# Attention with a mixture of experts: the first batch's expert choice, one part's layer norm terms, and the order of the units' transposes

**Trace summary.** The page is one execution under the profiler, slowest core; times in us unless marked ns, Lnnn a source line. Parts: engine busy times, 40 slices in busy tenths (PEclk is TensorE's granted clock), DMA queues, the critical chain, the costliest instruction groups (busy, mean ns, idle before and its releaser), DMA issues.

```text
span 956.6 us, 18939 instructions
## 1 busy us (share of the span) xinstructions
PE 917.3 (96%) x7530; PEld 903.9 (94%) x7530; DVE 672.5 (70%) x891; ACT 629.5 (66%) x784; POOL 709.3 (74%) x424
## 2 busy tenths in 40 slices
PE   5898999899999999999999999999999999999988
PEld 5798898888999999999999999999999999999987
DVE  7677875434777777777777767777777676767787
ACT  2664355456676767677767777677767676767675
POOL 2677700071469898989898989898989898989853
PEclk9899999999999999999999999999999999999999
DMA  9776547774011010101010101010101010100101
GB/s 309 270 258 215 178 135 217 204 228 149 12 34 58 10 62 6 62 12 57 16 53 22 50 23 45 23 46 23 45 28 40 28 40 29 39 29 17 34 12 56
DMA packets 53864, 75.95 MB, mean 79 GB/s; under 512 B 6033, under 2 KB 35218, under 8 KB 53394
## 3 DMA queue, kind: packets, MB, share of 16 engines
q1 hardware_dynamic: 41728, 47.72, 16.6%
q0 software_dynamic: 6144, 16.79, 5.6%
q10 hardware_dynamic: 5906, 10.24, 2.9%
HBM read 39.60 MB, written 35.13 MB: 78 GB/s over the span
## 4 chain that ended last, share of the span: by engine, by line
POOL 46%; PE 23%; issue 19%; DVE 5%; ACT 4%; DMA 3%; SPq 0%; POOLq 0%; ACTq 0%; DVEq 0%
POOL p_lo L1315 25%; POOL ring L1307 15%; PE ps_s L747 7%; POOL yg L1299 6%; PE ps_y L816 3%; PE ps_o L1123 2%; PE ps_o L1125 2%; PE ps_o L1124 2%; DMA expert_out_scratch<-y_sb 1%; PE ps_v L458 1%; DMA x_all<-in_x 1%; PE ps_t L804 1%; PE ps_v L445 1%; ACT x_all L211 1%; PE ps_r L471 1%
## 5 line engine op out<-in xcount | busy, mean ns | idle before, releaser
L1315 POOL TENSOR_TENSOR p_lo<-ring,p_hi 128x1024 fp32r<-128x1024 f32 x118 | 283.7, 2404 | 90.9 <-ACT p_hi L1196 90.9
L747 PE MATMUL ps_s<-xq_hi,k_hi 128*128 128x256 f32 x1008 | 285.6, 283 | 1.9 <-issue 1.7
L747 PE MATMUL ps_s<-xq_lo,k_hi 128*128 128x256 f32 x1008 | 284.5, 282 | 0.0
L747 PE MATMUL ps_s<-xq_hi,k_lo 128*128 128x256 f32 x1008 | 284.5, 282 | 0.0
L1123 PE MATMUL ps_o<-vals,p_hi 128*128 128x258 f32 x960 | 273.0, 284 | 5.6 <-POOL p_lo L1315 3.5
L1307 POOL TENSOR_TENSOR ring<-ring,top_z 128x1024 f32<-128x1024 f32 x112 | 271.1, 2420 | 1.0
L1125 PE MATMUL ps_o<-vals,p_lo 128*128 128x258 f32 x960 | 271.0, 282 | 0.0
L1124 PE MATMUL ps_o<-vals,p_hi 128*128 128x256 f32 x960 | 270.7, 282 | 0.0
L775 DVE SCALAR_TENSOR_TENSOR ring<-ps_s,ring 128x1024 f32<-128x1024 f32 x126 | 153.9, 1222 | 117.4 <-ACT ps_s L757 117.4
L753 ACT ACTIVATE ring<-ps_s 128x1024 f32<-128x1024 f32 x126 | 129.5, 1028 | 103.9 <-PE ps_s L747 103.0
L1196 ACT CAST p_hi<-ring 128x1024 fp32r<-128x1024 f32 x128 | 134.5, 1050 | 93.4 <-PE ps_o L1125 89.4
(11 more groups left out here) (224 smaller groups left out, 1181.5 us busy)
## 6 DMA issues: line engine op xcount, KB each, us to landing
xr<-expert_rows_scratch SPq DMA_DIRECT2D x39, 256.0 KB, 3.5
expert_out_scratch<-y_sb ACTq DMA_DIRECT2D x39, 256.0 KB, 3.4
xn_t_scratch<-k_hi SPq DMA_DIRECT2D x16, 256.0 KB, 3.5
xn_t_scratch<-k_lo SPq DMA_DIRECT2D x16, 256.0 KB, 3.9
xq_hi<-xn_t_scratch SPq DMA_DIRECT2D x16, 256.0 KB, 2.6
xq_lo<-xn_t_scratch SPq DMA_DIRECT2D x16, 256.0 KB, 2.9
x_in<-in_x SPq DMA_DIRECT2D x32, 128.0 KB, 2.1
out_y<-x_in SPq DMA_DIRECT2D x32, 128.0 KB, 1.8
```

What stands on the lines that cost most here:

```text
L747: mm = nc.tensor.matmul(chunk_ps(s)[:, kt, :], left, right, start=n == 0, stop=n == 3 * KD - 1)
L1315: nc.gpsimd.tensor_tensor(p_lo[:, e % PBUF], ring[e % RING][:], p_hi[:, e % PBUF].bitcast(F32), ALU.subtract).then_inc(p_lo_done, 1)
```

**Timings so far.**

| what | value |
|---|---|
| time, median of 3 | 959.9 us (958.44 to 960.06) |
| the profiled execution: its own time, its span | 958.36 us, 956.6 us |
| busy: PE, DVE, ACT, POOL | 917.3, 672.5, 629.5, 709.3 us |
| 20 to 30 us: PE, DVE, ACT busy; granted clock | 5.29, 8.19, 5.08 us; 0.71 |
| 30 to 40 us: PE, DVE, ACT busy; granted clock | 8.23, 5.10, 7.63 us; 0.95 |
| 172 to 222 us (units): PE, DVE, ACT busy | 44.20, 19.29, 29.10 us |
| 320 to 900 us: PE busy | all 580 us |
| layer norm terms of the first part on VectorE | first operation at 6.72 us, steps 0.20 us apart, last at 11.12 us |
| second scaling of group 4's rows on ScalarE ends | 29.6 us |
| first indirect store of scattered rows | 33.07 us |

**Computes.**

```python
x = L0_attn_x                                   # (1, 4096, 256)
xn = _layernorm(x, axis=-1)
# attention
q = xn @ Wq.T + bq;  k = xn @ Wk.T + bk;  v = xn @ Wv.T + bv
qk = einsum('bsd,btd->bst', q, k)
theta = 0.5 + 0.2 * sigmoid(qk) + 0.15 * tanh(qk) + 0.1 * relu(qk)
s = (softmax(theta) @ v) @ Wo.T + bo
# experts: 8, the best 2 of each row
gates = softmax(xn @ gate_w.T + gate_b)
top_gates, top_idx = top_k(gates, 2)
expert_out = einsum('bsh,eoh->bseo', xn, expert_w) + expert_b
g = silu((take(expert_out, top_idx) * top_gates).sum(axis=2))
x = x + s * g
```

**Patch.** Six edits. (1) ScalarE copies the logits ahead of the value half, with a semaphore of their own, and takes the second group's copies before it normalises group 2; VectorE makes the first batch's choice right behind the first values' low half, with the statistics of the third part split around it. (2) The ranks of that batch come before the transposes of group 3 on TensorE, without the six filler products. (3) The third part's layer norm terms go from GpSimd to VectorE, at step 3 of the loop, by a slightly shorter sequence. (4) That sequence serves the first part too. (5) The units' rows are transposed two units ahead, not one. (6) At chunk 8 the tanh of half the score comes behind the first cast of `p_hi`, not ahead of it.

```diff
--- before.py
+++ after.py
@@ -232,6 +232,27 @@
             even, odd = stats[:, tiles, 1], stats[:, tiles, 4]
             twice_mean, half_diff, v, g, r = (a[:, tiles] for a in (total, spread, var, newton, rstd))
             engine.wait_ge(stats_done, XEND[part])
+            if unit is nc.vector:
+
+                unit.tensor_tensor(half_diff, even, odd, ALU.subtract)
+                step.count(unit.tensor_tensor(v, stats[:, tiles, 2], stats[:, tiles, 5], ALU.add))
+                unit.tensor_tensor(twice_mean, even, odd, ALU.add)
+                unit.memset(x_all[:, tiles, 0:1], 1.0)
+                step.wait()
+                unit.scalar_tensor_tensor(half_diff, half_diff, 0.25, half_diff, ALU.mult, ALU.mult)
+                step.wait_for(unit.tensor_scalar(v, v, 1.0 / D, EPS, ALU.mult, ALU.add))
+                step.wait_for(unit.tensor_tensor(v, v, half_diff, ALU.add))
+                unit.tensor_scalar(half_diff, v, -0.5, None, ALU.mult)
+                step.wait_for(unit.tensor_scalar(r.bitcast(I32), v.bitcast(I32), -0.5, RSQRT_MAGIC, ALU.mult, ALU.add))
+                if beside:
+                    beside()
+                for _ in range(3):
+                    step.wait_for(unit.tensor_tensor(g, r, r, ALU.mult))
+                    step.wait_for(unit.tensor_tensor(g, g, half_diff, ALU.mult))
+                    step.wait_for(unit.scalar_tensor_tensor(r, g, 1.5, r, ALU.add, ALU.mult))
+                step.wait_for(unit.tensor_tensor(g, twice_mean, r, ALU.mult))
+                unit.tensor_scalar(shift[:, tiles], g, -0.5, None, ALU.mult).then_inc(ln_done[part], 1)
+                return
             unit.tensor_tensor(twice_mean, even, odd, ALU.add)
             unit.tensor_tensor(half_diff, even, odd, ALU.subtract)
             step.wait_for(unit.tensor_tensor(v, stats[:, tiles, 2], stats[:, tiles, 5], ALU.add))
@@ -241,8 +262,6 @@
             step.wait_for(unit.tensor_tensor(half_diff, half_diff, half_diff, ALU.mult))
             step.wait_for(unit.tensor_tensor(v, v, half_diff, ALU.add))
             step.wait_for(unit.tensor_scalar(r.bitcast(I32), v.bitcast(I32), -0.5, RSQRT_MAGIC, ALU.mult, ALU.add))
-            if beside:
-                beside()
             for _ in range(3):
                 step.wait_for(unit.tensor_tensor(g, r, r, ALU.mult))
                 step.wait_for(unit.tensor_tensor(g, g, v, ALU.mult))
@@ -380,7 +399,7 @@
 
             vals = sb("vals", [P, NT, VW + D], F32R)
             ps_v = ps("ps_v", [P, 2, GT, BANK], phase12)
-            vg_ready, v_hi = sem("vg_ready"), sem("v_hi")
+            vg_ready, v_hi, l_done = sem("vg_ready"), sem("v_hi"), sem("l_done")
             gate_steps, both_done, rank_ready, cum_done = map(sem, ("gate_steps", "both_done", "rank_ready", "cum_done"))
             diff_ready, gexp_ready = sem("diff_ready"), sem("gexp_ready")
             xq_loaded, scores = [sem("xq_loaded0"), sem("xq_loaded1")], sem("scores")
@@ -418,7 +437,6 @@
 
             @block.gpsimd
             def _(pool):
-                layer_norm_terms(pool, nc.gpsimd, Steps(pool, ln_steps[2]), 2)
                 for b, end in enumerate(BEND):
                     if b == 1:
                         pool.wait_ge(qk_folded, 2)
@@ -463,7 +481,8 @@
 
                     n = BATCHES[b] * GT
                     after(pe, cum_done, b)
-                    busy(ps_r[:, 2 * P:3 * P], 6)
+                    if b > 0:
+                        busy(ps_r[:, 2 * P:3 * P], 6)
                     pe.wait_ge(both_done, b + 1)
                     out = ps_r[:, 0:BT * E].rearrange("p (t e) -> p t e", e=E)
                     nc.tensor.matmul(out[:, 0:n], ones[:], before[:].broadcast_to([P, n, E]), start=True, stop=False)
@@ -478,8 +497,8 @@
                 values(0)
                 values(1)
                 xn_transposes(pe, 2)
+                ranks(0)
                 xn_transposes(pe, 3)
-                ranks(0)
                 for f in range(2, 2 * NG):
                     if f + 2 < NG:
                         xn_transposes(pe, f + 2)
@@ -506,8 +525,8 @@
             def _(act):
                 def split_v(f):
                     act.wait_ge(vg_ready, f + 1)
-                    nc.scalar.copy(vals[:, f * GT:(f + 1) * GT, 0:D], ps_v[:, f % 2, :, 0:D])
-                    nc.scalar.copy(logits[:, f * GT:(f + 1) * GT, :], ps_v[:, f % 2, :, D:VG]).then_inc(v_hi, 1)
+                    nc.scalar.copy(logits[:, f * GT:(f + 1) * GT, :], ps_v[:, f % 2, :, D:VG]).then_inc(l_done, 1)
+                    nc.scalar.copy(vals[:, f * GT:(f + 1) * GT, 0:D], ps_v[:, f % 2, :, 0:D]).then_inc(v_hi, 1)
 
                 def split_k(g):
                     act.wait_ge(k_ready, g + 1)
@@ -534,8 +553,8 @@
 
                 xn_high(act, 1)
                 split_v(0)
+                split_v(1)
                 normalise(act, 2)
-                split_v(1)
                 xn_high(act, 2)
                 normalise(act, 3)
                 xn_high(act, 3)
@@ -595,7 +614,7 @@
                 def pick_first(b):
 
                     n, tiles = batch(b)
-                    dve.wait_ge(v_hi, BEND[b])
+                    dve.wait_ge(l_done, BEND[b])
                     after(dve, diff_ready, b)
                     gate.wait_for(nc.vector.tensor_reduce(top1[:, 0:n], logits[:, tiles], AX.X, ALU.max))
                     gate.wait_for(nc.vector.tensor_tensor(equal[:, 0:n], logits[:, tiles],
@@ -651,16 +670,17 @@
                                                    ALU.mult, ALU.mult).then_inc(weighted, 1)
 
                 xn_low(dve, 1)
-                statistics(dve, range(XEND[1], XEND[1] + 9))
+                statistics(dve, range(XEND[1], XEND[1] + 6))
                 split_v(0)
-                statistics(dve, range(XEND[1] + 9, XEND[2]))
-                split_v(1)
                 pick_first(0)
                 pick_second(0)
+                split_v(1)
+                statistics(dve, range(XEND[1] + 6, XEND[1] + 8))
+                slots(0)
+                logit_diffs(0)
                 xn_low(dve, 2)
-                slots(0)
+                statistics(dve, range(XEND[1] + 8, XEND[2]))
                 xn_low(dve, 3)
-                logit_diffs(0)
                 for f in range(2, 2 * NG):
                     if f + 2 < NG:
                         xn_low(dve, f + 2)
@@ -678,6 +698,8 @@
                     if f == A_STEP + 1:
                         dve.wait_ge(a_high, 1)
                         nc.vector.tensor_tensor(a_lo[:], ps_a[:], a_hi[:].bitcast(F32), ALU.subtract).then_inc(a_low, 1)
+                    if f == 3:
+                        layer_norm_terms(dve, nc.vector, Steps(dve, ln_steps[2]), 2)
                     if f - 2 in BEND[:1]:
                         gate_weights(0)
                     if f - 3 in BEND[1:]:
@@ -842,10 +864,12 @@
                             pe.wait_ge(table_ready, 1)
                             busy(ps_t[:, 0, 0, 0:P], 12)
                             transposes(0)
+                            transposes(1)
                             pe.wait_ge(b_done, UNITS_FROM)
                         col = pe.value_load(table[0:1, 1, u:u + 1], min_val=0, max_val=(E - 1) * D)
-                        if u + 1 < NU:
-                            transposes(u + 1)
+                        pe.wait_ge(t_lo, u + 1)
+                        if u + 2 < NU:
+                            transposes(u + 2)
                         experts(u, col)
 
             @block.scalar
@@ -1175,7 +1199,7 @@
 
                     for s in range(EARLY, NS + PV_LAG):
                         j, c = s // CPB, s % CPB
-                        if s < NS:
+                        if EARLY < s < NS:
                             after(act, p_lo_done, s - RING + 1)
                             tanh_half(act, s)
                         if s < NS:
@@ -1194,6 +1218,8 @@
                             act.wait_ge(exp_done, e + 1)
                             after(act, pv_done, e - PBUF + 1)
                             nc.scalar.copy(p_hi[:, e % PBUF], er[:]).then_inc(p_hi_done, 1)
+                        if s == EARLY:
+                            tanh_half(act, s)
                         if s < NS:
                             tanh_full(act, s)
                         if c == 0 and 1 < j < NB:
```

**Predicted.** TensorE was taken to bound the kernel, never idle from about 320 to 900 us, so earlier savings reach the end in full. 1.0 + 1.8 + 1.5 = 4.3 us, from 959.9 to 955.6 us, range 952.8 to 958.6.

**Outcome.** New time over old: 1.0026, so close to no change.

The changed kernel takes 962.09 us (median of 9, 961.07 to 963.55) against 959.89 us (median of 9) for the kernel before on the same chip: a ratio of 1.0026, 95% interval 1.0014 to 1.0038. It is slower by 0.26%; 955.6 us was forecast. The profiled execution of the changed kernel took 962.09 us, with a span of 960.3 us.

The account below looks back on a forecast made before the run.

Parts of the forecast that it names:

- 1.0 us in the opening: Before the units: group 4's transposes and ScalarE go on about 1.9 us earlier, less possible delays; counted gain 1.0 us.
- 1.8 us from transposing the units' rows further ahead: Units: TensorE's 3.0 us wait for the low halves goes, but ScalarE's store waits stay; counted gain 1.8 us.
- 1.5 us at the hand-over to the attention: Chunk 8: TensorE's 1.6 us wait for the first p_lo goes, since the cast precedes tanh; counted gain 1.5 us.
- the step in the opening that put the layer norm terms against VectorE's idle gaps: Opening: terms cost VectorE some 3.3 us against gaps of 1.28 and 1.6; second batch's ranks delayed by about 1 us.
- The earlier choice alone: Opening: choice earlier and no fillers let group 4's transposes start near 29.8 instead of 31.70 us; ScalarE about 1.9 us earlier.
- GpSimd's earlier scatter: Opening: without the layer norm terms GpSimd scatters five us earlier, which nothing waits for; no gain counted.
- the ring of two output buffers: Units: ScalarE waits 5.7 us for the two output buffers to be stored; this keeps its pace, limiting the gain to 1.8 us.
- the wait of 3.0 us for the low halves: Units: TensorE's wait, claimed to go when the transposes stand one unit further ahead.
- The forecast's strongest way to a slower kernel: Groups 2 and 3 at half clock (1.55 us more each), picks 3.3 us late, units' gain lost: near 962.5 us; slower 0.08.

Follow-up runs that it names:

- a kernel with the old opening on the same chip: The kernel before with only the units' rows transposed two units ahead: 953.85 us, ratio 0.9973 (0.9961 to 0.9985).

**Why the kernel became slower where a gain was forecast.**

The main cause of the slower time is the third part's layer norm terms on VectorE. They stand in its queue ahead of the second batch's expert choice, so TensorE waits 3.7 us for the ranks' input where it had waited 0.4 us. Its clock falls to 1.2 GHz behind this wait and once more 40 us later. With this edit alone on the kernel before, it became 1.11% slower (0.86 to 1.36). With this edit alone undone in the changed kernel, the time was 0.35% under the kernel before (0.20 to 0.50) instead of 0.26% over it: a swing of 5.9 us. The swing is smaller than the 10.6 us of the edit by itself, in part because, with the terms back on GpSimd, the scattered rows came late and the stretch with the units took 2.8 us longer than in the changed kernel.

The forecast was a sum of three gains: 1.0 us in the opening, 1.8 us from transposing the units' rows further ahead, 1.5 us at the hand-over to the attention; 4.3 us in all. All three gains are there in the traces, each of another size than forecast, and the one in the units not by the way that was forecast. What failed is the step in the opening that put the layer norm terms against VectorE's idle gaps and counted about 1 us of delay, with nothing for the clock.

- **The delay was mis-sized.** The forecast took the terms for 3.3 us of work (measured: 3.36, from 38.12 to 41.48 us) and counted about 1 us of delay, because VectorE had gaps of 1.3 and 1.6 us nearby. But those gaps stand ahead of the value halves, where VectorE waits for ScalarE. The terms were put behind such a gap, not into it: VectorE still idled 1.7 us for the third group's values and then began the terms. The whole duration went into the delay: with the clock kept up by fillers, the ranks started 3.6 us later than in the same kernel with the terms on GpSimd (44.00 against 40.44 us), and the score products 3.5 us later.
- **The clock behind the new wait had no term at all.** The forecast priced a slow clock only for the products of groups 2 and 3, before 34 us. With fillers in both waits, so that TensorE stood just as long but not idle, the kernel took 955.5 us against 957.3 for the kernel before; its ratio is 0.9988 where the changed kernel's is 1.0026, so about 3.7 us of the loss are the clock's (1.6 to 5.7, as wide as the two intervals). With fillers at the fifth batch alone the ratio was 0.9993. In the traces the fall behind the second batch costs 2.8 us and that behind the fifth 2.6 us, before the units; with the layer norm edit alone on the kernel before it was 2.5 and 3.2 us.
- **The fifth batch's fall is not due to a longer wait there.** It follows 1.9 us of idleness that the kernel before has too, at the same place, with the clock at 1.00 throughout. By the Trainium skill (TensorE: Matmul & The Clock Gate, "Part 1: The HAM clock gate") the gate follows how busy the array was recently, over a window that runs free of the kernel. The traces are consistent with the second half: the same wait of 1.9 us behind the same fillers starts at 82.5 us in the changed kernel and is followed by a fall, and at 77.2 us in the kernel before and is not. That the shift of 5.3 us is what brings it into a bad place is argued, not shown; shown is that fillers remove the fall.
- **The earlier choice alone** was forecast right in its first link: the fourth group's transposes began 1.8 us earlier (forecast 1.9). But the products behind them ran at a low clock, at 0.42 us in place of 0.28, and the copy of their values came only 1.0 us earlier. With the layer norm terms on GpSimd the score products began 0.6 us earlier than in a kernel with the old opening on the same chip: that is what the forecast's 1.9 us came to. The forecast called ScalarE the busiest engine until 40 us; the figures of the kernel before say VectorE from 20 to 30 us (8.19) and TensorE from 30 to 40 (8.23 against ScalarE's 7.63).
- **GpSimd's earlier scatter** was called something that nothing waits for. The first scatter did start 4.5 us earlier (28.54 against 33.07 us), but the second batch's choice came later, and the last scatter started at 125.87 instead of 120.56 us. TensorE waited only 0.5 us for the units' rows, since the opening had lost more. The slack is small: with the terms on GpSimd, the last scatter ended at 126.1 us and TensorE waited 2.6 us for the rows, with a slow clock after it.
- **Units: the term was too small.** 1.8 us were counted, since the ring of two output buffers was thought to keep its pace. Measured on TensorE from chunk 0's to chunk 8's scores: 3.1 us less in the changed kernel, 3.7 with the new order alone, whose whole time fell by 0.27% (0.15 to 0.39). ScalarE's wait for the stores grew from 6.9 to 8.6 us and took no gain away: TensorE's wait for the evictions behind it fell from 1.7 to 0.5 us. But the forecast's reason was wrong: the wait of 3.0 us for the low halves did not go, it is 5.0 us in the changed kernel and 3.7 with the new order alone, now ahead of the transposes. That the new order is the cause is shown; how it saves the time is argued from the queues: a unit's transposes, cast and low half had to run one behind the other within one unit's products, and now the cast and the low half have the next transposes' time as well.
- **Hand-over: the term was too large.** Of the wait of 1.6 us, 0.9 to 1.0 us came back. The tanh of chunk 8 now comes behind the cast, and VectorE's theta of that chunk is awaited 0.8 us by chunk 10's scores, a dependence that the old wait had hidden.

In the profiled execution it adds up: 7.9 us lost up to the first score product (about 3.5 of delay and 5.4 of clock, less the 0.6 us gained, which makes 8.3), 3.1 regained up to chunk 8's scores in the units, 1.0 at the hand-over: 3.8 us by these terms, 3.7 measured in the span. The forecast's strongest way to a slower kernel, half clock through the products of groups 2 and 3, the full 3.3 us of delay and no gain in the units, was put near 962.5 us (its terms, put on the forecast's 955.6, give 962.8). The measured 962.1 us is close to it by luck. The delay was right. But only group 2's products ran at the low clock, the units kept their gain, and the two later falls, the largest cost, do not stand in it.

**What to carry to other kernels.**

An engine's idle time can be spent only at the place in its queue where it stands: before work is moved into a "gap", see whether the gap comes before or after the new instructions, and what the first instruction behind them releases. When a move creates or lengthens a wait of TensorE, price two things: the delay, and the clock after it (here 3.5 and 5.4 us). Where a wait can't be avoided, filler products of its length keep the clock: with 15 more of them at one wait and 8 at another the kernel won back about 3.7 us, though the delay stayed. They cost nothing only as long as they end before what TensorE waits for has come.

**What the runs showed of the hardware that was not expected.**

The mean clock of the same program differs between its executions. Of 48 timed executions of the kernel before on the two other chips, 39 had a mean granted clock of 0.993 or more and a median of 957.3 us; the other 9 had 0.986 to 0.991 and a median of 961.6 us. All nine executions of the changed kernel had 0.985 to 0.989. It looks as if the edit made certain what had happened now and then, but no trace of one of those nine executions is at hand, so where their clock fell is not shown.

Small products slow down too: six of the ranks' products of 32 columns took 1.47 us at the low clock instead of 0.83 us. ScalarE, which comes behind them, waited 7.3 us at this place; with fillers in TensorE's wait and the clock up it waited 5.0 us, so 2.3 us of its wait are the clock's.
